# The opening loads and first transposes of an eight-core attention and feed-forward kernel

## The diff under test

The first two x tiles are loaded by one DMA each and not by four of 512 columns. GpSimd clears its accumulator first, then waits for the first x tile, and only then asks for the first weights. The transposes of the first pair go tile by tile, all 16 k of tile 0 and then all of tile 1, in place of alternating between the tiles for each k. The first product of every plain unit waits for its x in groups of four k, ahead of each group, in place of once for all 16.

```diff
@@ load_x
-            if il < 2:
-                for c in range(4):
-                    cols = slice(c * 512, (c + 1) * 512)
-                    e.dma_start(x_t[il][:, cols], x_in[il * 128:(il + 1) * 128, cols]).then_inc(d_xc[il][c], 16)
-                return
             e.dma_start(x_t[il % NXT], x_in[il * 128:(il + 1) * 128, :]).then_inc(d_x[il % NXT], 16)
@@ scale_x2
-            if il >= 2:
-                e.wait_ge(d_x[il % NXT], 16 * x_loads(il))
-            else:
-                for c in range(4):
-                    e.wait_ge(d_xc[il][c], 16)
+            e.wait_ge(d_x[il % NXT], 16 * (il // NXT + 1))
@@ prog_gpsimd
         e.dma_start(idtb, ident_in).then_inc(d_id, 16)
+        e.memset(sqacc.rearrange("p a t -> p (a t)"), 0.0).then_inc(g_self, 1)
+        e.wait_ge(d_x[0], 16)
         load_w(0)
-        e.memset(sqacc.rearrange("p a t -> p (a t)"), 0.0).then_inc(g_self, 1)
         scale_x2(0)
@@ prog_tensor
+        def first_transposes():
+            e.wait_ge(d_id, 16)
+            for ti in range(2):
+                e.wait_ge(g_x2, ti + 1)
+                for k in range(NKT):
+                    ins = e.transpose(psb[4 + k // 4][:, k % 4 * 256 + ti * 128:k % 4 * 256 + (ti + 1) * 128],
+                                      xn2b[ti][:, k * 128:(k + 1) * 128], idtb)
+                    if ti == 1 and k % 4 == 3:
+                        ins.then_inc(t_tp, 1)
@@ plain
             if part == 0:
-                e.wait_ge(a_x2, 2 * (2 * n + halves[-1] + 1))
-                e.wait_ge(v_x2, 2 * (2 * n + halves[-1] + 1))
                 e.wait_ge(d_w[s], 32 * LOADS[USE_LOAD[u]][2])
...
             for k in range(NKT):
+                if part == 0 and k % 4 == 0:
+                    e.wait_ge((a_x2, v_x2)[k // 4 % 2], 2 * (2 * n + halves[-1]) + k // 8 + 1)
                 ins = e.matmul(ps[(2 * u + part) % 4][:, cols], (wA, wB)[part][s][:, k, :],
@@
-        pair(0)
+        first_transposes()
         both(0, 0)
```

More of the change, by code:

```diff
@@ L311, in build_program @@
     d_cst, d_id = sem("d_cst"), sem("d_id")
-    d_xc = [[sem(f"d_xc{i}_{c}") for c in range(4)] for i in range(2)]
     d_x = [sem(f"d_x{i}") for i in range(NXT)]
@@ L348, in build_program @@
     v_self, a_self, g_self = sem("v_self"), sem("a_self"), sem("g_self")
-    def x_loads(il):
-        return il // NXT + (0 if il % NXT < 2 else 1)
     def row(ap):
@@ L1401, in transposes_x2 @@
             bank = 4 + kg
-            if s == 0:
-                e.wait_ge(d_id, 16)
             e.wait_ge(g_x2, 2 * q + 2)
```

## What the kernel has to compute

```python
xn = _layernorm(x)
Xn = _layernorm(xn) * gamma + beta                  # the attention's own layer norm
Q, K, V = split(Xn @ W_in + b_in, 3)                # 2048 -> 3 * 2048
K, V = _rotary(K, 1024), _rotary(V, 1024)
A = 0.5 * sum(_cos_sim(K) * _cos_sim(V), axis=-2) + 0.5
s = (A[:, None, :] * Q) @ W_out + b_out + xn
gate, up = _qlinear(xn, wq_gate, s_gate), _qlinear(xn, wq_up, s_up)   # 2048 -> 5632, int weights
g = _silu(_qlinear(_silu(gate) * up, wq_down, s_down))                # 5632 -> 2048
out = x + s * g
```

## The kernel as it stood

| | |
|---|---|
| time, median of 3 runs (lowest to highest) | 2763.63 us (2627.19 to 2876.82) |
| time of the profiled execution | 2626.71 us |
| its span, slowest core (core 5) | 2625.2 us |
| spans of the eight cores | 2605.4 to 2625.2 us |
| mean granted TensorE clock | 0.993 to 0.996 |
| PE busy | 2538.3 us (97%) |
| DVE, ACT, POOL busy | 1452.1, 638.2, 523.1 us |
| chain that ended last | PE 90%, DVE 5%, DMA 2%, issue 2%, ACT 1% |
| DMA share, 10 to 22, 22 to 32, 32 to 44, 44 to 60 us | 0.98, 1.00, 1.03, 1.02 |
| PE busy, 100 to 200 us | 98.75 us |

### One profiled run, no edit

One profiled execution on the slowest core, in us unless ns is written; L12 is line 12 of the kernel. 1 busy time (PEld: TensorE's weight loads), 2 busy tenths in 40 slices (PEclk: granted clock), 3 DMA queues, 4 the chain that ended last, 5 costly groups with the idle time before them and its releaser, 6 DMA issues.

```text
span 2625.2 us, 37023 instructions; the slowest of 8 cores (2605.4 to 2625.2 us)
## 1 busy us (share of the span) xinstructions
PE 2538.3 (97%) x12144; PEld 1171.6 (45%) x12144; DVE 1452.1 (55%) x2157; ACT 638.2 (24%) x848; POOL 523.1 (20%) x528
## 2 busy tenths in 40 slices
PE   4899999999899999999999999999989999999999
PEld 3544344445344444444444444444434444444444
DVE  4578777755666766776765556555433332222332
ACT  3432223333342333233333323320000000000000
POOL 4555444313120000332320000002221000000000
PEclk9999999999999999999999999999999999999999
DMA  9716343559673645867758554548997535455522
GB/s 244 145 39 107 62 89 69 107 119 212 150 172 65 128 90 111 155 144 152 146 106 138 102 101 86 100 112 233 244 273 245 203 137 176 165 187 171 174 86 69
DMA packets 144795, 368.51 MB, mean 140 GB/s; under 512 B 16992, under 2 KB 58080, under 8 KB 136160
## 3 DMA queue, kind: packets, MB, share of 16 engines
q0 software_dynamic: 28400, 118.54, 27.9%
q1 hardware_dynamic: 85104, 166.85, 21.5%
q10 hardware_dynamic: 31104, 80.75, 8.7%
HBM read 409.10 MB, written 98.57 MB: 193 GB/s over the span
## 4 chain that ended last, share of the span: by engine, by line
PE 90%; DVE 5%; DMA 2%; issue 2%; ACT 1%; POOL 0%; DVEq 0%; SPq 0%; ACTq 0%; POOLq 0%
PE ps L1462 55%; PE ps L1567 23%; PE ps L1556 7%; PE ps L1429 3%; DMA s_scr<-xs 1%; DVE sumB L868 1%; DVE bnst L783 1%; DMA x_t<-x 1%; PE ps L1456 1%; PE ps L1410 0%; DVE xT L868 0%; DVE hst L1027 0%; DVE wA L895 0%; DVE m L966 0%; DVE wS L882 0%
## 5 line engine op out<-in xcount | busy, mean ns | idle before, releaser
L1567 PE MATMUL ps<-wdB,hT 128*128 128x512 bf16 x2816 | 607.9, 379 | 0.0
L1462 PE MATMUL ps<-xT,wS 128*128 128x512 bf16 x2048 | 485.5, 380 | 8.6 <-ACT m4s L1265 7.5
L1567 PEld LDWEIGHTS ps<-wdB,hT 128*128 128x128 bf16 x2816 | 275.5, 98 | 332.2
L1462 PEld LDWEIGHTS ps<-xT,wS 128*128 128x128 bf16 x2048 | 200.5, 98 | 251.8 <-issue 11.6
L1462 PE MATMUL ps<-xT,wA 128*128 128x512 bf16 x1024 | 244.0, 381 | 13.4 <-DVE m L966 13.4
L1462 PE MATMUL ps<-xT,wB 128*128 128x512 bf16 x1024 | 241.9, 379 | 6.9 <-DVE wS L883 4.2
L1133 DVE TENSOR_TENSOR fst<-ps,sdB 128x512 f32<-128x512 f32 x64 | 44.2, 691 | 369.2 <-PE ps L1567 350.7
L1462 PE MATMUL ps<-sumB,wA 128*128 128x512 bf16 x1024 | 242.7, 380 | 0.0
L1462 PE MATMUL ps<-sumB,wB 128*128 128x512 bf16 x1024 | 241.9, 379 | 0.0
L1462 PE MATMUL ps<-sumB,wS 128*128 128x512 bf16 x1024 | 241.9, 379 | 0.0
L1389 ACT ACTIVATE fst<-fst 128x512 f32<-128x512 f32 x64 | 40.3, 629 | 799.9 <-DVE fst L1133 799.9
(11 more groups left out here) (105 smaller groups left out, 2563.1 us busy)
## 6 DMA issues: line engine op xcount, KB each, us to landing
wdB<-wd_scr ACTq DMA_DIRECT2D x24, 1408.0 KB, 12.6
wA<-wg POOLq DMA_DIRECT2D x49, 512.0 KB, 7.2
wB<-wu POOLq DMA_DIRECT2D x49, 512.0 KB, 10.1
h_scr<-hst ACTq DMA_DIRECT2D x176, 128.0 KB, 3.2
wd_scr<-wd POOLq DMA_DIRECT2D x64, 352.0 KB, 12.4
hT<-h_scr ACTq DMA_DIRECT2D x16, 1408.0 KB, 12.0
x_h<-x SPq DMA_DIRECT2D x32, 512.0 KB, 8.7
x_y<-x SPq DMA_DIRECT2D x64, 256.0 KB, 5.8
```

Of the source, the lines that this page charges most:

```text
L1462: ins = e.matmul(ps[bank], a[:, k, :], b[:, k, :], start=(first and k == 0), stop=(last and k == 7), skip_group_check=not (first and last))
L1567: ins = e.matmul(ps[O_BANKS[t % 8]], hT[il // 4][:, k, il % 4 * 128:(il % 4 + 1) * 128], wdB[SLOT_OF[n]][:, k, :], start=(k == 0), stop=(k ...
```

## Expected

TensorE was taken as the bound, 97% of the span busy, with only idle time before the first two products to win. Of 2 to 4 us carried to the end, 2626.7 - 3.7 = 2623 us, 8 in 10 between 2612 and 2636.

## Timing with the edit

New time over old: 0.9951, so close to no change.

The changed kernel is faster by about half a per cent: the ratio to the kernel before is 0.9951, 95% interval 0.9930 to 0.9971. On 2624 us that is 13 us, between 8 and 18. The forecast was 3.7 us.

The account below looks back on a forecast made before the run.

Parts of the forecast that it names:

- no change beyond 2%: Whole kernel time: within 2% of the kernel before, chance 0.97; faster by over 2% 0.01, slower by over 2% 0.02.
- the arrival of the x tiles: Opening loads: whole first x tile by about 12 us, second some 3 us earlier, about 18 us in place of 21.39.
- the path: Opening, TensorE: first product starts at about 30 us, released by weights, 3 us before 33.23; 2 to 4 us reach the end.
- The waits by four k: First product: needing only one group of four k, it could start near 28 us on the x side.
- The other way: Opening: DMA engines idle early, both first products wait for weights about 5 us beyond today's start, 2632 us; no own chance given.

## Afterwards

### Why the prediction was wrong

Its direction and its "no change beyond 2%" hold. The range of times, 2612 to 2636 us, was met only at its lower end: the undisturbed times are 2604.37 to 2616.66 us, and half of them lie below 2612. The size was wrong: 3.7 us were forecast and 13 us measured (8 to 18).

**The main cause of the measured gain** is that the first two x tiles are each loaded by one DMA. In the kernel before, tile 0 was complete at 15.6 us and the statistics of tile 1 started at 20.5; after, at 7.4 and 11.8. With this part alone, and the weights still asked for at 2.3 us, they came at 7.6 and 11.9 us. Every core has one wait of TensorE for VectorE that is 5.17 us long in all of these kernels and lies behind the whole opening; its end is used as a mark. It stands at 277.8 us in the kernel before and at 267.1 in the changed one, 10.7 us earlier; with the whole tiles alone it came 7.5 us earlier, and the cores' mean span fell by 9.3 us (2614.7 to 2605.4). Taken back one at a time from the changed kernel, the waits by four k were worth 1.3 to 2.2 us at the mark, the late request for the weights 1.7 us, and the transposes tile by tile 0.4 us, which is within noise. These come to between 10.5 and 11.8 us, against 10.7; each rests on one profiled execution, whose cores differ by 2 to 3 us.

**The first step that failed: the arrival of the x tiles.** The prediction put tile 0 at 12 us by extending the pace of three column pieces (9.15 us) to four, and tile 1 3 us earlier, at 18 us. It laid the delay to the weights that are in flight, and the one DMA per tile was put at nothing. They came at 7.4 and 11.8 us, 8.2 and 8.7 us earlier than before. With four DMAs per tile kept and the weights asked for late, tile 0 came at 11.4 us: the forecast of 12 was right for that kernel and not for the one with a single DMA per tile. In that form the late weights did help tile 1, whose statistics started at 12.7 us in place of 20.5. With one DMA per tile early weights cost the two tiles nothing (7.6 and 11.8 us). The rest of the sum hung on this step. The weights are asked for when tile 0 is there, so on the slowest core wB was asked for at 7.9 us and not at 12; it took 18.3 us to land, where 17.9 had been put, and the first product, which waits for it, started at 26.4 us and not at 30. By the prediction's own path that alone would have given 7 us and not 3 (an estimate: 33.2 less 26.4).

**The second step that failed: the path.** The prediction took the start of the first products, "released by weights, 3 us earlier than 33.23", as what is carried to the end. They were released by weights: PE waited 12.1 us for wB in place of 1.4. But they started 5.7 and 6.2 us earlier, and the mark came 10.7 us earlier, since those two products were not what set the time. The chain of waits of the kernel before goes from the landing of tile 1 through VectorE's statistics and copies to ScalarE's copies for the fourth pair of tiles at 75.83 us, and the product behind them started only at 80.06 us, after 7 us of idle time. The copies moved by 9.2 us, as the tiles did (9.8 us on the slowest core), while PE's waits for weights fell into time that PE would have spent waiting for x. With the weights asked for early the first product started 3.8 us sooner (22.9 against 26.7 us) and the second 1.0 us sooner, and the mark came 1.7 us later, not sooner: the weights then held back the load of the fourth x tile, with which the chain of that run begins (28.14 us). The right path alone would not have saved the forecast. With its own 3 us for the tiles the chain gives 3 us too; with the measured arrival it gives the 8 to 10.

**The waits by four k.** The prediction credited them at the first product. There they bring nothing, as the weights come last (26.8 us without them, 26.7 with). They pay at the product behind the fourth pair, which the prediction left out: PE can start on the first eight k while ScalarE copies the rest. With one wait in their place the mark came 2.2 us later.

**The other way.** The prediction named a way by which the kernel would have ended slower, both first products waiting for weights 5 us beyond the old start. It didn't come about: they started 5.7 and 6.2 us earlier (medians).

**What stays open.** The mark moved by 10.7 us; the ratio says 13, with 8 to 18 inside its interval, so the two agree. In the two profiled executions the cores gained 15.5 us on average (2615.8 to 2600.3), 5.0 of them behind the mark, where the prediction expected nothing to move. All of that is waits of PE, which sum to 23.0 us per core behind the mark before and 17.6 after. Some are long and differ by core: near 640 to 690 us, and near 1950 us for the weights of the output projection. The table of what PE waited for shows them, in total us, times, longest, on the slowest core before:

```profile
PE ps L1462 <- ACT m4s L1265: 7.5, 1, 7.5
PE ps L1556 <- DVE woB L954: 7.5, 1, 7.5
```

and after:

```profile
PE ps L1548 <- DVE woB L938: 8.5, 1, 8.5
...
PE ps L1448 <- ACT xT L1229: 4.1, 1, 4.1
```

The waits of over 2 us sum by core to 0 to 15.0 us before (mean 7.4) and 0 to 12.6 us after (mean 5.6). Whether the change shortens the waits behind the mark or chance does is open: with one wait in place of the waits by four k, the stretch from the mark to the end took 2338.1 us on average, as in the kernel before (2338.2), and 2333.2 in the changed kernel.

### What to carry to other kernels

Price each part of a change by itself: here the part that was put at nothing, one DMA in place of four, brought most of the gain. Read a change to an opening by the chain of waits and not by the wait that ended last at one instruction of the busiest engine: a new wait costs nothing where that engine would wait for something else soon after. A load that heads the chain is worth trying as one DMA with long rows; cut in pieces so that work could start on the first, it came later as a whole here, and the other queue took a larger share of the engines meanwhile. Where times scatter by 10 us, a wait of fixed length that every core has is a sharper meter than the time, and the mean over the cores of many executions is a second one.

### What the runs showed of the hardware

A tile of 1 MB asked for as one DMA came at 7.6 us after the span's start; as four DMAs of 32 rows, with the same 8 KB rows and the same bytes, beside the same early weights, at 10.7 us, and the second tile at 18.3 against 11.9 us. As four DMAs of 128 rows of 2 KB they came at 15.6 and 20.5 us. The other queue's share of the engines in the first 8 us was 1.3% with one DMA per tile and 20 and 21% with four (medians over the cores), and on the slowest cores its first transfer of 32 KB landed in 10.0 us with one and in 5.1 and 7.0 with four. So the share that a queue gets here goes with how much one of its DMAs brings, or with how fast they are issued (eight took 4.1 us and two 0.9), and not with the length of the rows or the bytes asked for.

Another queue is not all of it. With the weights asked for late, four DMAs of 128 rows of 2 KB still brought tile 0 at 11.4 us, where one brought it at 7.4. Why is not shown.

The Trainium skill, page "DMA: Bandwidth & Descriptors", section "Queues, rings and completion order", states that each DMA engine goes round the queues that have work and takes a whole packet of several descriptors from one before it turns to the next. The runs above agree in direction: a queue whose DMAs bring each engine 64 KB (1 MB over 16) shuts the other out for longer than one whose DMAs bring it 16 KB. The turns themselves are in no trace here, so this stays a possible mechanism and not a shown one.

The rate of one engine while it served the x queue in the first 8 us was 15 GB/s with four DMAs of either form (medians 15.4 with rows of 2 KB, 14.7 with 8 KB) and 17 with one DMA per tile (16 to 19 by core). So longer rows by themselves did not raise it.

TensorE's clock fell during a wait: in the kernel after, behind 4.48 us of idle time, 16 products of 256 columns took 3.57 us (38.26 us) with a granted clock of 0.50, the lower level of 1.2 GHz, and later ones of the same form 1.91 us with a granted clock of 1.00 (44 to 48 us), the upper level of 2.4 GHz.
